# Seven mask rows in the score products and 32-wide triangles beside the values product, in place of full-width mask products, in the second layer's causal attention

## The chip, the cores and the metric

The kernel runs on one NeuronCore of a Trainium2 chip. The metric is the device time of one execution in microseconds (us), as the median of several runs. Profiles are of one execution each.

## The reference

The program computes four layers on 8 sequences of 256 tokens with 128 channels. Each layer is `x = x + attention(norm(x)) + ffn(norm(x))`. The change touches the second layer's attention (`L1`) and, in passing, a table for the third layer's. The second layer's attention, with 16 heads of 8 channels:

```python
q = _apply_rope(q)
k = _apply_rope(k)
scale = 1.0 / math.sqrt(HEAD_DIM)
att = jnp.einsum('bhqd,bhkd->bhqk', q, k) * scale
causal = jnp.tril(jnp.ones((Tx, Tx), dtype=bool))
att = jnp.where(causal[None, None], att, -jnp.inf)
att = jax.nn.softmax(att, axis=-1)
y = jnp.einsum('bhqk,bhkd->bhqd', att, v)
```

The third layer's decay table, of which the change moves two steps, is `Wmat = jnp.where((jj < ii)[None], w[:, None, None] ** e[None], 0.0) + jnp.eye(Q) * u[:, None, None]`, with `e = jnp.maximum(ii - jj - 1, 0)`.

## The kernel before

Every engine has its own instruction list, written out by hand; semaphores order them (`Steps` numbers the increments, and a `wait_ge` on `st.at("name")` waits for one of them). Nothing schedules: the order in the code is the order on the engine.

Queries and keys of the second layer are held as three bf16 parts each, so that a score product of 72 rows (`PR`, 9 combinations of parts times 8 channels) gives about f32 accuracy. SP packs them per sequence into one of four buffers (`qpk`, `kpk`, filled by `pack(b)`), after the buffer's last use four sequences earlier (`C{b-4}_3`).

The softmax needs each query's maximum before its exponential, so the scores are computed twice. Work goes in groups (b, u): sequence b, and u one of four sets of four heads.

- `scores(b, u)`, L1766: queries on partitions, into PSUM banks 0, 1 and 2 (n = 0, 1, 2). A full-width product of the identity with the mask table `causalb` writes the mask, the score products are added. Each bank's last product releases DVE (`S{b}_{u}_{n}`), which reduces the bank to negated maxima (`maxima`, L2030: one operation at L2035, two at L2040). The next group's product into that bank waits for that reduction.
- After a sequence's four groups, DVE's `split` (L2044) cuts the maxima into three bf16 parts, TensorE's `turn_max` (L1844) transposes them, ACT's `max_row` copies them, and SP's `shift(b)` writes them as three more rows (`NM`) beside the queries. Ones stand in these rows beside the keys; POOL's memsets of `ones_rows` (L2970, L2983) put them there, and `pack` waits for them.
- `turned(b, u)`, L1795: the same scores with keys on partitions, already less the maximum (75 rows), into banks 3 and 4 and then bank 5. Full-width mask products go first into banks 3 (L1806) and 5 (L1815). The increments `A{b}_{u}` and `C{b}_{u}` release ACT's exponentials e (L1986) and f (L1990). The next group's turned products wait for those.
- `values(b, u)`, L1822: the probabilities times the values, f32, with 32 weight columns each: four products go to four column groups of the array, first L1835 over 256, then L1839 over 128 columns. The order in the profile counts a f32 product as two records.

The main loop (L1907) does, for each b and u: turned(b, u), scores(b + 2, u), then a step of the output (`turn_max`, `turn_out`, `turn_back`), then the values of the group before, then at four places an output projection. So scores run two sequences ahead; those of sequences 0 and 1 stand before the loop, between the f32 products of the feed-forward network (`hidden`, L1726). For b = 6 and 7 there are no scores left.

On the side (`t2_act`, `t2_dve`), ACT makes the third layer's 16 decay tables during sequences 2 to 5, one per group, and DVE multiplies each by the table `before` (L2179) and adds the bonus (L2181).

## Time and profile before

| | |
|---|---|
| median of 3 runs | 831.89 us (830.59 to 832.25) |
| profiled execution, its own time | 824.48 us |
| its span, first to last instruction | 822.5 us |
| mean granted TensorE clock | 0.955 |
| TensorE busy | 726.9 us, 88% |
| DVE busy | 429.3 us, 52% |
| ACT busy | 314.4 us, 38% |
| second layer's attention loop | from about 395 to 499 us of the span |

The profiled execution is one, and shorter than the runs of the median. Busy time of an engine is an average over stages with different limits, so the stretch of the change has to be read by itself. "Idle before <-X" gives what ended an engine's wait; "issue" is a wait for nothing that the profile shows.

### The profile page before, as it was taken

What the parts mean: (1) busy time and instruction counts of PE and PEld (TensorE: products, weight loads), DVE (VectorE), ACT (ScalarE), POOL (GpSimd) and SP (SyncE); (2) the same over time, 40 slices, a digit from 0 to 9 for tenths busy, and PEclk for the clock granted to TensorE, in tenths of its full rate; (3) what the DMA queues carried; (4) which work ended last, traced back from release to release, by engine and by line L of the source; (5) the groups of instructions that cost most, each with busy time, mean ns of one, the idle gap of its engine ahead of it and who ended that gap; (6) DMA issues with size and microseconds to landing.
All of it is one profiled execution on the core that took longest, in us unless ns stands there. A gap on an engine that the chain in (4) does not pass through costs nothing.

```text
span 822.5 us, 12782 instructions
## 1 busy us (share of the span) xinstructions
PE 726.9 (88%) x4449; PEld 447.0 (54%) x4449; DVE 429.3 (52%) x1115; ACT 314.4 (38%) x643; POOL 216.7 (26%) x253
## 2 busy tenths in 40 slices
PE   5999899797899999999999997978999989719993
PEld 2544577343344444454677663646777736518882
DVE  1677354345322020443578832736666667727883
ACT  4342333523553332312566665442232355302220
POOL 0177000573600000002000001451222234744552
PEclk9999999999999999999999999988999999859996
DMA  9970200128937140103256106776675210112324
GB/s 348 423 178 26 65 13 27 55 48 104 305 88 133 33 77 20 32 20 68 39 87 106 16 3 284 235 197 105 117 140 114 45 52 17 53 51 62 83 66 159
DMA packets 83693, 84.16 MB, mean 102 GB/s; under 512 B 8321, under 2 KB 77978, under 8 KB 82736
## 3 DMA queue, kind: packets, MB, share of 16 engines
q1 hardware_dynamic: 77936, 73.40, 34.1%
q0 software_dynamic: 5696, 9.96, 5.7%
q8 instruction: 36, 0.59, 0.3%
q14 instruction: 25, 0.20, 0.1%
HBM read 52.99 MB, written 31.91 MB: 103 GB/s over the span
## 4 chain that ended last, share of the span: by engine, by line
PE 66%; DMA 9%; ACT 7%; DVE 6%; issue 5%; SPq 4%; POOL 3%; DVEq 0%; POOLq 0%; ACTq 0%
PE ps L1726 13%; DMA work<-xg 5%; PE ps L1019 3%; PE ps L1368 3%; POOL xg L881 3%; SPq L2356 3%; PE ps L1034 3%; PE ps L1035 3%; PE ps L1835 2%; PE ps L1131 2%; PE ps L1145 2%; PE ps L1133 2%; PE ps L1762 2%; PE ps L1810 2%; PE ps L1791 2%
## 5 line engine op out<-in xcount | busy, mean ns | idle before, releaser
L1726 PE MATMUL ps<-work,wb 128*128 128x512 f32 x256 | 112.3, 593 | 0.0
L1726 PEld LDWEIGHTS ps<-work,wb 128*128 128x128 f32 x256 | 47.7, 190 | 55.9 <-issue 55.8
L867 POOL DMA_INDIRECT xg<-work,slots x48 | 51.7, 1077 | 58.8 <-DVE work L676 35.5
L1951 ACT ACTIVATE work<-ps,cols 128x512 f32<-128x512 f32 x32 | 22.0, 686 | 94.3 <-PE ps L1726 94.3
L2602 ACT ACTIVATE work<-ps,work 128x128 f32<-128x128 f32 x96 | 27.4, 368 | 77.0 <-PE ps L2459 77.0
L892 POOL DMA_INDIRECT work<-yg,slots x32 | 32.8, 1024 | 80.5 <-DMA yg<-work 71.0
L1353 POOL DMA_INDIRECT yg<-work x39 | 38.1, 977 | 37.8 <-DVE work L1430 21.5
L2692 DVE TENSOR_TENSOR work<-ps,wb 128x512 f32<-128x512 f32 x64 | 41.9, 682 | 11.7 <-PE ps L2482 11.5
L1368 PE MATMUL ps<-work 128*128 128x128 f32 x312 | 44.8, 288 | 2.4 <-DVE work L1414 2.0
L1986 ACT ACTIVATE work<-ps 128x1024 f32<-128x1024 f32 x32 | 32.7, 1022 | 34.5 <-PE ps L1810 34.4
L2983 POOL MEMSET work<- 11x4096 bf16 x1 | 3.5, 3504 | 159.3 <-ACT work L1515 159.3
L2428 POOL DMA_INDIRECT yg<-work,wb x24 | 23.7, 989 | 81.1 <-DVE work L2683 81.1
L1368 PEld LDWEIGHTS ps<-work 128*128 128x128 f32 x312 | 39.1, 197 | 6.6 <-DVE work L1414 5.6
L2014 DVE SCALAR_TENSOR_TENSOR work<-ps,cols,work 128x512 f32<-128x512 f32 x16 | 11.7, 749 | 58.5 <-ACT work L1940 46.3
L2040 DVE TENSOR_REDUCE work<-ps 128x2 f32<-128x512 f32 x64 | 40.9, 682 | 0.0
L2035 DVE TENSOR_REDUCE work<-ps 128x4 f32<-128x512 f32 x32 | 22.1, 692 | 32.3 <-PE ps L1783 32.2
L1401 ACT ACTIVATE work<-ps 128x256 f32<-128x256 f32 x39 | 14.9, 383 | 62.8 <-PE ps L1368 62.8
L1048 ACT ACTIVATE work<-ps 128x512 f32<-128x512 f32 x32 | 19.0, 596 | 45.8 <-PE ps L1034 43.8
L1034 PE MATMUL ps<-xn,wa 128*128 128x512 f32 x64 | 33.5, 605 | 1.9 <-DVE work L1057 1.4
L881 POOL DMA_INDIRECT xg<-work,slots x32 | 31.4, 982 | 12.7 <-issue 9.1
L1035 PE MATMUL ps<-xn,wa 128*128 128x512 f32 x64 | 33.3, 603 | 0.0
L1179 DVE TENSOR_TENSOR work<-work,ps 128x320 f32<-128x320 f32 x32 | 15.6, 486 | 31.4 <-PE ps L1133 29.5
(386 smaller groups left out, 1635.4 us busy)
## 6 DMA issues: line engine op xcount, KB each, us to landing
wa<-in_w SPq DMA_DIRECT2D x1, 7680.0 KB, 21.9
xg<-work SPq DMA_DIRECT2D x3, 2145.0 KB, 15.9
wa<-in_w SPq DMA_DIRECT2D x1, 6144.0 KB, 18.6
work<-parts_k SPq DMA_DIRECT2D x30, 192.0 KB
work<-parts_r SPq DMA_DIRECT2D x24, 192.0 KB
wa<-parts_q SPq DMA_DIRECT2D x18, 192.0 KB
wa<-parts_k SPq DMA_DIRECT2D x18, 192.0 KB
parts_k<-work SPq DMA_DIRECT2D x24, 128.0 KB, 2.4
```

The costliest lines, as they stand in the source:

```text
L867: eng.indirect_dma_start(xg[L], bass.IndirectOffsetOnAxis(ap=slots[:, k, t:t + 1], axis=0), rows, None, bounds_check=SLOTS[L] - 1, oob_is_ ...
L881: eng.indirect_dma_start(xg[3], bass.IndirectOffsetOnAxis(ap=slots[:, k, t:t + 1], axis=0), xt[3][k][:, t, :], None, bounds_check=SLOTS[3] ...
L892: eng.indirect_dma_start(GOT[0][:, k * N + t * P:k * N + (t + 1) * P], None, yg[0], bass.IndirectOffsetOnAxis(ap=slots[:, k, t:t + 1], axi ...
L1034: eng.matmul(bank(n % 2), sf_w[SF_COL[n]][0], tile(xn, i), start=True, stop=True).then_inc(st.sem, 1)
L1035: eng.matmul(bank(2 + n % 2), sf_w[SF_COL[n]][1], tile(xn, i), start=True, stop=True).then_inc(st.sem, 1)
L1353: eng.indirect_dma_start(yg[3], bass.IndirectOffsetOnAxis(ap=x_to[3][k], axis=0), x_out[3][k], None, bounds_check=2 * N - 1, oob_is_err=Fa ...
L1368: mm = eng.matmul(ps[:, G3_BANK[m % 3], n * P:(n + 1) * P], x_w[3][m % 3][:, n * P:(n + 1) * P], x_T[3][m % 3], start=True, stop=True)
L1726: mm = eng.matmul(bank(H_BANK[o]), tern[nm][:, k * 512 + o * P:k * 512 + (o + 1) * P], src[k], start=(k == 0), stop=(k == 3))
L1986: eng.activation(pt0[u % 2].rearrange("p (j c q) -> p c j q", j=4, c=2), ps[:, 3:5, :].rearrange("p c (j q) -> p c j q", j=4), ACT.Exp)\
L2040: eng.tensor_reduce(nmx[b % 2][:, at:at + 5:4], ps[:, n, :].rearrange("p (h k) -> p h k", h=2), AX_X, ALU.max, negate=True).then_inc(st.se ...
L2602: a = eng.activation(x_h[2][m % 3][:, n * P:(n + 1) * P], ps[:, F2_BANK[m % 2], n * P:(n + 1) * P], ACT.Gelu, bias=x_b1[m % 3][:, n:n + 1])
L2692: eng.tensor_tensor(aT[g % 3], bank(S2_BANK[g % 2]), decay[:, n % 4 * T:(n % 4 + 1) * T], ALU.mult)\
```

## The change

The mask is cut into blocks of 32 by 32 (`TRI`). What lies wholly above the block diagonal is masked inside the score products: seven more rows (`MR`) beside queries and keys, with -1e30 where the query's block is before block r and 1 where the key's block is r. What is left are the triangles on the diagonal, which products with 32 weight columns add into the banks, four per bank part, one for each column group of the array.

Scores and turned scores now go first in their banks, bank by bank in turn; the triangles of all five bank parts (`causal_turned`, then `causal`) follow in one stretch, and directly behind them the values of the group before. The steps `turn_max`, `turn_out` and `turn_back` stand behind the values. The increments for DVE and ACT sit on the triangles.

The ten fixed rows beside queries and keys come by DMA from a new input `rows1`, issued on POOL's queue, in place of the memsets. In the third layer's table the factor `before` goes: the lag is 1e34 where it was 0, and DVE adds the bonus in sequences 6 and 7, two tables in a group.

```diff
+TRI = 32
+MR = SEQ // TRI - 1
+NM = 3
...
+        KEYS, ROWS = PR + MR, PR + MR + NM
+        pack_mem = [wa[0:ROWS, k * 4096:(k + 1) * 4096] for k in range(3)] + [work[0:ROWS, 0:4096]]
...
-            def scores(b, u):
-                qk, kk = qpk[b % 4][0:PR], kpk[b % 4][0:PR]
-                if u == 0:
+            def triangles(out, lhsT, rhs):
+                heads = out.shape[1]
+                for j in range(P // TRI):
+                    part = slice(j * TRI, (j + 1) * TRI)
+                    mm = eng.matmul(out[part, :, part], lhsT[:, part],
+                                    rhs[:, part].rearrange("p (o k) -> p o k", o=1).broadcast_to([P, heads, TRI]),
+                                    start=False, stop=True, skip_group_check=True)
+                mm.then_inc(st.sem, 1)
+            def scores(b, u, n):
+                qk, kk = qpk[b % 4][0:KEYS], kpk[b % 4][0:KEYS]
+                if (u, n) == (0, 0):
                     eng.wait_ge(packed1[b % 4], 96 * (b // 4 + 1))
                 hs = in_group(u)
-                for n in range(3):
-                    bk = ps[:, n, :]
-                    if (b, u) != (0, 0):
-                        eng.wait_ge(dv.sem, dv.at(f"m{b}_{u - 1}_{n}" if u else f"m{b - 1}_3_{n}"))
-                    else:
-                        eng.wait_ge(gd.sem, gd.at(f"h{NT - 1}_3"))
-                    if n == 0:
-                        eng.matmul(bk.rearrange("p (h k) -> p h k", h=4), identb,
-                                   causalb.rearrange("p (o k) -> p o k", o=1).broadcast_to([P, 4, P]),
-                                   start=True, stop=False, skip_group_check=True)
-                        for j, h in enumerate(hs):
-                            mm = eng.matmul(bk[:, j * P:(j + 1) * P], qk[:, h, 0:P], kk[:, h, 0:P],
-                                            start=False, stop=(j == 3), skip_group_check=True)
-                    else:
-                        o2 = bk.rearrange("p (h k) -> p h k", h=2)
-                        eng.matmul(o2[:, :, P:SEQ], identb,
-                                   causalb.rearrange("p (o k) -> p o k", o=1).broadcast_to([P, 2, P]),
-                                   start=True, stop=False, skip_group_check=True)
-                        for j, h in enumerate(hs[2 * n - 2:2 * n]):
-                            mm = eng.matmul(o2[:, j, :], qk[:, h, P:SEQ], kk[:, h, :],
-                                            start=False, stop=(j == 1), skip_group_check=True)
-                    mm.then_inc(st.sem, 1)
+                bk = ps[:, n, :]
+                if (b, u) != (0, 0):
+                    eng.wait_ge(dv.sem, dv.at(f"m{b}_{u - 1}_{n}" if u else f"m{b - 1}_3_{n}"))
+                else:
+                    eng.wait_ge(gd.sem, gd.at(f"h{NT - 1}_3"))
+                if n == 0:
+                    for j, h in enumerate(hs):
+                        eng.matmul(bk[:, j * P:(j + 1) * P], qk[:, h, 0:P], kk[:, h, 0:P],
+                                   start=(j == 0), stop=(j == 3), skip_group_check=True)
+                else:
+                    for j, h in enumerate(hs[2 * n - 2:2 * n]):
+                        eng.matmul(bk[:, j * SEQ:(j + 1) * SEQ], qk[:, h, P:SEQ], kk[:, h, :],
+                                   start=(j == 0), stop=(j == 1), skip_group_check=True)
+            def causal(b, u):
+                triangles(ps[:, 0, :].rearrange("p (h k) -> p h k", h=4), identb, causalb)
+                for n in (1, 2):
+                    triangles(ps[:, n, :].rearrange("p (h k) -> p h k", h=2)[:, :, P:SEQ], identb, causalb)
             def turned(b, u):
                 qk, kk = qpk[b % 4], kpk[b % 4]
                 if u == 0:
                     eng.wait_ge(shifted1[b % 4], 16 * NM * (b // 4 + 1))
-                before = f"{b}_{u - 1}" if u else f"{b - 1}_3"
                 if (b, u) != (0, 0):
-                    eng.wait_ge(ac.sem, ac.at("e" + before))
+                    eng.wait_ge(ac.sem, ac.at(f"e{b}_{u - 1}" if u else f"e{b - 1}_3"))
                 else:
                     eng.wait_ge(ac.sem, ac.at("mrow1"))
-                eyes = identb.rearrange("p (o q) -> p o q", o=1).broadcast_to([P, 4, P])
-                eng.matmul(ps[:, 3, :].rearrange("p (h q) -> p h q", h=4), causalb, eyes,
-                           start=True, stop=False, skip_group_check=True)
                 for c in range(2):
                     for j, h in enumerate(in_group(u)):
-                        mm = eng.matmul(ps[:, 3 + c, j * P:(j + 1) * P], kk[:, h, 0:P], qk[:, h, c * P:(c + 1) * P],
-                                        start=(c == 1 and j == 0), stop=(j == 3), skip_group_check=True)
-                mm.then_inc(st.sem, 1)
+                        eng.matmul(ps[:, 3 + c, j * P:(j + 1) * P], kk[:, h, 0:P], qk[:, h, c * P:(c + 1) * P],
+                                   start=(j == 0), stop=(j == 3), skip_group_check=True)
+            def turned_later(b, u):
+                qk, kk = qpk[b % 4], kpk[b % 4]
                 if (b, u) != (0, 0):
-                    eng.wait_ge(ac.sem, ac.at("f" + before))
-                eng.matmul(ps[:, 5, :].rearrange("p (h q) -> p h q", h=4), causalb, eyes,
-                           start=True, stop=False, skip_group_check=True)
+                    eng.wait_ge(ac.sem, ac.at(f"f{b}_{u - 1}" if u else f"f{b - 1}_3"))
                 for j, h in enumerate(in_group(u)):
-                    mm = eng.matmul(ps[:, 5, j * P:(j + 1) * P], kk[:, h, P:SEQ], qk[:, h, P:SEQ],
-                                    start=False, stop=(j == 3), skip_group_check=True)
-                mm.then_inc(st.sem, 1)
+                    eng.matmul(ps[:, 5, j * P:(j + 1) * P], kk[:, h, P:SEQ], qk[:, h, P:SEQ],
+                               start=(j == 0), stop=(j == 3), skip_group_check=True)
+            def causal_turned():
+                for k in (3, 5):
+                    triangles(ps[:, k, :].rearrange("p (h q) -> p h q", h=4), causalb, identb)
...
             for b in range(B + 1):
                 for u in range(4):
+                    if b + 2 < B:
+                        scores(b + 2, u, 0)
                     if b < B:
                         turned(b, u)
                     if b + 2 < B:
-                        scores(b + 2, u)
+                        scores(b + 2, u, 1)
+                    if b < B:
+                        turned_later(b, u)
+                    if b + 2 < B:
+                        scores(b + 2, u, 2)
+                    if b < B:
+                        causal_turned()
+                    if b + 2 < B:
+                        causal(b + 2, u)
+                    if u == 0 and b:
+                        values(b - 1, 3)
+                    if u and b < B:
+                        values(b, u - 1)
                     if u == 0 and 0 < b < B - 1:
                         turn_max(b + 1)
                     if u == 1 and b:
                         turn_out(b - 1)
                     if u == 2 and b:
                         turn_back(b - 1)
-                    if u == 0 and b:
-                        values(b - 1, 3)
-                    if u and b < B:
-                        values(b, u - 1)
                     if (b, u) in OUT_AT:
                         out_project(OUT_AT[b, u])
...
-                eng.tensor_scalar(lam, lam, 1e30, -1.0, ALU.min, ALU.mult).then_inc(st.sem, 1)
+                eng.tensor_scalar(lam, lam, 1e3, 1e-30, ALU.min, ALU.max).then_inc(st.sem, 1)
+                eng.wait_ge(st.sem, st.at("bound"))
+                eng.tensor_scalar(lam, lam, -1.0, None, ALU.mult).then_inc(st.sem, 1)
                 eng.tensor_scalar(lamc, lamc, 1e30, -1.0, ALU.min, ALU.mult).then_inc(st.sem, 1)
                 eng.wait_ge(st.sem, st.at("lamm"))
                 eng.tensor_scalar(expo, lam, tab("rev_j"), None, ALU.mult).then_inc(st.sem, 1)
-            if (b, u) in DECAY_AT:
-                n = DECAY_AT[b, u]
-                h = head2(n)
+            for n in BONUS_AT.get((b, u), ()):
                 dn = decay[:, n * P:(n + 1) * P]
                 eng.wait_ge(ac.sem, ac.at(f"d{n}"))
-                eng.tensor_tensor(dn, dn, tab("before"), ALU.mult).then_inc(st.sem, 1)
-                eng.wait_ge(st.sem, st.at(f"m{n}"))
-                eng.scalar_tensor_tensor(out=dn, in0=ident, scalar=col("u_bc", h), in1=dn, op0=ALU.mult, op1=ALU.add)\
-                   .then_inc(st.sem, 1)
+                eng.scalar_tensor_tensor(out=dn, in0=ident, scalar=col("u_bc", head2(n)), in1=dn, op0=ALU.mult,
+                                         op1=ALU.add).then_inc(st.sem, 1)
...
-            for m in ones_rows[0:3]:
-                eng.memset(m, 1.0).then_inc(ones_set, 1)
-            eng.wait_ge(ones_set, 3)
+            for m in fixed_rows[0:3]:
+                eng.dma_start(m, d["rows1"]).then_inc(rows_set, 16)
+            eng.wait_ge(rows_set, 16 * 3)
...
-            eng.memset(ones_rows[3], 1.0).then_inc(ones_set, 1)
-            eng.wait_ge(ones_set, 4)
+            eng.dma_start(fixed_rows[3], d["rows1"]).then_inc(rows_set, 16)
...
-    t["lag"] = np.maximum(q - j - 1, 0)
-    t["before"] = j < q
+    t["lag"] = np.where(j < q, q - j - 1, 1e34)
...
+    blk = np.arange(SEQ)[None, :] // TRI
+    r = np.arange(1, MR + 1)[:, None]
+    later = np.concatenate([(blk == r).astype(np.float32), np.ones((NM, SEQ), np.float32)])
+    sooner = np.concatenate([np.where(blk < r, np.float32(NEG), np.float32(0)), np.zeros((NM, SEQ), np.float32)])
+    both = np.stack([np.tile(v, (1, H)) for v in (sooner, later)], axis=1).astype(np.float32)
+    rows1 = (both.view(np.uint32) >> 16).astype(np.uint16).reshape(MR + NM, -1).view(np.float32)
```

TensorE's order in the main loop, in the second group of sequence 1 (b = 1, u = 1), from its first product up to `turn_out`; `c1_act` and `c1_dve` are the increments of ACT and DVE in this attention. Before:

```order
L1806 MATMUL ps<-bft 128x512 [waits c1_act]
L1810 MATMUL ps<-wa 128x128 x8
L1815 MATMUL ps<-bft 128x512 [waits c1_act]
L1818 MATMUL ps<-wa 128x128 x4
L1779 MATMUL ps<-bft 128x512 [waits c1_dve]
L1783 MATMUL ps<-work 128x128 x4
L1787 MATMUL ps<-bft 128x2x128 [waits c1_dve]
L1791 MATMUL ps<-work 128x256 x2
L1787 MATMUL ps<-bft 128x2x128 [waits c1_dve]
L1791 MATMUL ps<-work 128x256 x2
L1867 MATMUL ps<-tabs,work 128x128 [waits c1_act,g1_dve]
```

With the change (L1792 and L1796 are the scores, L1816 and L1825 the turned scores, L1774 the triangles, 12 with 128 columns and 8 with 64):

```order
L1792 MATMUL ps<-work 128x128 [waits c1_dve]
L1792 MATMUL ps<-work 128x128 x3
L1816 MATMUL ps<-wa 128x128 [waits c1_act]
L1816 MATMUL ps<-wa 128x128 x7
L1796 MATMUL ps<-work 128x256 [waits c1_dve]
L1796 MATMUL ps<-work 128x256
L1825 MATMUL ps<-wa 128x128 [waits c1_act]
L1825 MATMUL ps<-wa 128x128 x3
L1796 MATMUL ps<-work 128x256 [waits c1_dve]
L1796 MATMUL ps<-work 128x256
L1774 MATMUL ps<-bft 32x4x32 x12
L1774 MATMUL ps<-bft 32x2x32 x8
```

The five full-width products from `bft` are gone, and 20 narrow ones stand at the end; the waits for DVE and ACT that stood at the mask products stand at the score products.

The end of the same group and the start of the next. Before (L1867 is `turn_out`, L1835 and L1839 the values):

```order
L1791 MATMUL ps<-work 128x256 x2
L1867 MATMUL ps<-tabs,work 128x128 [waits c1_act,g1_dve]
L1867 MATMUL ps<-tabs,work 128x128 x3
L1835 MATMUL ps<-work,wa 32x256 [waits c1_act,c1_pool]
L1835 MATMUL ps<-work,wa 32x256 x3
L1839 MATMUL ps<-work,wa 32x128 x4
L1806 MATMUL ps<-bft 128x512 [waits c1_act]
L1810 MATMUL ps<-wa 128x128 x8
```

With the change (L1846 and L1850 are the values, L1878 is `turn_out`):

```order
L1774 MATMUL ps<-bft 32x4x32 x12
L1774 MATMUL ps<-bft 32x2x32 x8
L1846 MATMUL ps<-work,wa 32x256 [waits c1_act,c1_pool]
L1846 MATMUL ps<-work,wa 32x256 x3
L1850 MATMUL ps<-work,wa 32x128 x4
L1878 MATMUL ps<-tabs,work 128x128 [waits c1_act,g1_dve]
L1878 MATMUL ps<-tabs,work 128x128 x3
L1792 MATMUL ps<-work 128x128 [waits c1_dve]
L1792 MATMUL ps<-work 128x128 x3
```

The values stand right behind the triangles, and `turn_out` behind the values.

Ahead of the loop, where the scores of sequence 0 stand between the f32 products of the feed-forward network (L1726 before, L1729 after). Before:

```order
L1726 MATMUL ps<-work,wb 128x512 x3
L1779 MATMUL ps<-bft 128x512 [waits g1_dve,c1_packed0]
L1783 MATMUL ps<-wa 128x128 x4
L1787 MATMUL ps<-bft 128x2x128 [waits g1_dve]
L1791 MATMUL ps<-wa 128x256 x2
L1787 MATMUL ps<-bft 128x2x128 [waits g1_dve]
L1791 MATMUL ps<-wa 128x256 x2
L1726 MATMUL ps<-work,wb 128x512 [waits p1_dve0]
```

With the change:

```order
L1729 MATMUL ps<-work,wb 128x512 x3
L1792 MATMUL ps<-wa 128x128 [waits g1_dve,c1_packed0]
L1792 MATMUL ps<-wa 128x128 x3
L1796 MATMUL ps<-wa 128x256 [waits g1_dve]
L1796 MATMUL ps<-wa 128x256
L1796 MATMUL ps<-wa 128x256 [waits g1_dve]
L1796 MATMUL ps<-wa 128x256
L1774 MATMUL ps<-bft 32x4x32 x4
L1774 MATMUL ps<-bft 32x2x32 x8
L1729 MATMUL ps<-work,wb 128x512 [waits p1_dve0]
```

Here no values product stands beside the triangles; full-width f32 products come before and behind.

## Rows read from the trace of the kernel before

**Rows 1.** The page's first line.
```profile
span 822.5 us, 12782 instructions
```

**Rows 2.** Stretches: busy of each engine, granted clock, DMA share, GB/s.
```profile
330.00:395.00 65.00, 63.10 (x221) 31.05 (x222) 27.17 (x43) 17.11 (x27) 4.50 (x5) 1.00 0.18 36
...
421.00:434.00 13.00, 13.00 (x172) 9.22 (x171) 10.64 (x24) 8.40 (x15) 0.53 (x2) 1.00 0.56 91
...
482.00:493.00 11.00, 11.00 (x153) 6.85 (x150) 1.53 (x3) 8.11 (x12) 0.00 (x0) 1.00 0.01 2
```

**Rows 3.** Chain of waits, values products of sequences 1 and 2: start, us.
```profile
416.32 0.57 PE ps L1835 x8
...
419.43 0.57 PE ps L1835 x8
...
422.59 0.57 PE ps L1835 x8
...
426.14 0.57 PE ps L1835 x8
...
429.47 0.57 PE ps L1835 x8
```

**Rows 4.** Timeline of TensorE in one group: start, us until the last result.
```profile
423.31 0.39 PE L1806 MATMUL ps<-bft 128*128 128x512 bf16 x1
423.54 0.61 PE L1810 MATMUL ps<-wa 75*128 75x128 bf16 x8
423.99 0.38 PE L1815 MATMUL ps<-bft 128*128 128x512 bf16 x1
...
425.54 0.60 PE L1867 MATMUL ps<-tabs,work 128*128 128x128 f32 x4
426.07 0.64 PE L1835 MATMUL ps<-work,wa 128*32 128x256 f32 x8
...
426.86 0.39 PE L1806 MATMUL ps<-bft 128*128 128x512 bf16 x1
```

**Rows 5.** Chain of waits ahead of the loop, masks of sequence 0.
```profile
345.40 0.22 PE ps L1779
...
345.84 0.11 PE ps L1787
...
346.51 0.43 PE ps L1726
```

**Rows 6.** Line L1839 in a window of 0.03 us, 422.97 to 423.00.
```profile
L1839 PE MATMUL ps<-work,wa x4: 272/273/273, 423.0 to 423.0; 128*32 128x128 f32 x4
```

**Rows 7.** Timeline of DVE, three reductions after a wait.
```profile
421.91 0.69 DVE L2035 TENSOR_REDUCE work<-ps 128x4 f32<-128x512 f32 x1 [0.34 <-PE ps L1783]
422.52 1.28 DVE L2040 TENSOR_REDUCE work<-ps 128x2 f32<-128x512 f32 x2
```

**Rows 8.** Timeline, the last split's end and TensorE's wait for it.
```profile
474.45 0.19 DVE L2056 TENSOR_TENSOR work<-work 128x32 bf16<-128x32 f32 x1
...
474.69 0.12 PEld L1855 LDWEIGHTS ps<-bft,work 128*96 128x96 bf16 x1 [0.83 <-DVE work L2056]
```

**Rows 9.** Timeline of ACT, one group's exponentials.
```profile
491.80 1.02 ACT L1986 ACTIVATE work<-ps 128x1024 f32<-128x1024 f32 x1 [0.35 <-PE ps L1810]
492.71 0.59 ACT L1990 ACTIVATE work<-ps 128x512 f32<-128x512 f32 x1
```

**Rows 10.** Chain of waits, values products in sequence 7, no scores left.
```profile
480.57 0.57 PE ps L1835 x8
...
482.58 0.57 PE ps L1835 x8
```

**Rows 11.** SP's issues for sequences 4 and 2; the second's time to landing.
```profile
405.24 0.81 SPq L1559 DMA_DIRECT2D wa<-parts_q  x1
...
411.23 1.82 SPq L1568 DMA_DIRECT2D wa<-work  x3
```
```profile
DMA to landing us min/median/max: 4.4/4.7/4.8
```

52 lines of the change are left out of this document (28 added, 24 removed).

## Prediction

> **What bounds the kernel now.** I read the page's head for the span [rows 1], then the table of stretches [rows 2]. In the second layer's attention TensorE is busy in every microsecond, at a granted clock of 1.00 (2.4 GHz); DVE is busy 10.64 us of 13 and ACT 8.40. So TensorE paces it. I then read the chain of waits for the period of one group [rows 3]: from values product to values product 3.11 us in a plain group, 3.16 when the maxima are turned too, 3.55 with four transposes of the result (`turn_out`), 3.33 with the two of `turn_back`; 13.15 us per sequence.
>
> The timeline of one such group shows what it is made of [rows 4]. Each mask product takes the time that its columns take: L1806 starts at 423.31 and L1810 at 423.54, so 0.22 us for 512 columns. The eight products of L1810 end at 423.99: 0.055 us per 128 columns. An f32 record of 512 columns takes 0.43 [rows 5], so 0.107 per 128. The values stretch runs from 426.07 to 426.86, 0.79 us; two passes over 256 and two over 128 columns are 0.64 of it, and 0.15 passes until the full-width weights can load again. Before it, four f32 transposes of 128 columns from 425.54 should end at 425.97, and the stretch starts at 426.07: 0.10 us to enter narrow tiles.
>
> **What the change takes away.** Per group five mask products: three of 0.22 and two of 0.11 us [rows 4, 5], with their gaps 0.89 us. In a group without scores two of them, 0.445.
>
> **What it adds.** Twenty products of 32 weight columns: three sets of four with 128 columns, two sets of four with 64. No bf16 product of that width is in the trace. Bounds: if a set's four tiles run together, a 128-column set costs one stream of 0.055 and a 64-column one 0.03; if each waits for the one ahead, four times that. The nearest row is the narrow f32 product: four of L1839 with four sets of weights all start at 423.0 [rows 6], and the eight L1835 records at 426.07, of 256 columns and so at least 0.11 us of stream each, are through in 0.64 [rows 4]. I take sets that overlap: 3 x 0.055 + 2 x 0.03 = 0.225 us, against 0.90 if they do not. Since the triangles stand next to the values, which are just as narrow, the loop still enters and leaves narrow tiles once per group. TensorE's own group becomes 3.11 - 0.89 + 0.225 = 2.45 us.
>
> A rule speaks against this. In rows: if each of the 20 starts came half a 128-column product (0.027 us) after the last, the triangles would cost 0.54, not 0.225; the row with four starts in one tenth of a microsecond [rows 6] contradicts it, but for f32, where each start has long streams behind it. The Trainium skill, "TensorE: Matmul & The Clock Gate", in "Wait — 56ns, not 53.3ns?", says start-to-start never falls below about 25 ns however few columns. That is rival C below.
>
> **A new wait.** The increments that release DVE and ACT now come from the triangles, behind all score products. So DVE gets its three banks at once, at the group's end, and has to reduce them before the same banks are written again. Counted from the start of the scores into the last bank: two products 0.22, entering narrow tiles 0.10, two turned sets 0.11, the first score set 0.02 until its last start, 0.22 for that product to end, 0.04 until DVE starts, 1.89 for three reductions (421.91 to 423.80 [rows 7]), 0.05 from DVE's end to TensorE's start (474.64 to 474.69 [rows 8]): 2.65 us. The banks are not doubled, so a plain group cannot be shorter: **2.65, not 2.45**. The exponentials give less: their loop, with e at 1.02 and f after 0.91 + 0.59 [rows 9], needs 2.5.
>
> DVE keeps room: it loses the 16 `before` products, and the bonus goes to sequences 6 and 7, where no maxima stand. Only `split`, four small operations of 0.19 [rows 8] with gaps, about 0.85, reaches past the 0.75 us that DVE idles in a plain group: 0.10 once per sequence. Queued behind the late banks are the reciprocal and `ytok`, which wait for `turn_out` anyway.
>
> So a sequence of four groups: 2.65 + (2.45 + 0.44 = 2.89) + (2.45 + 0.22 = 2.67) + 2.75 = 10.96 us against 13.15, 2.19 less.
>
> **The sum.**
> - Sequences 1 to 4: 4 x 2.19 = -8.8.
> - Sequence 0: its first group has no values (3.11 - 0.88 = 2.2 before) but DVE's 2.65 after, +0.45; three groups at -0.46: -0.9 with rounding.
> - Sequence 5, three groups: 3.16 + 3.55 + 3.33 - (2.65 + 2.89 + 2.67) = -1.8.
> - Ahead of the loop's first such wait, three masks of 0.22 and one of 0.11 go: -0.8.
> - Sequences 6 and 7 have no scores. A plain group is 2.01 us before [rows 10]. After, f's loop binds: later scores 0.22, entry 0.10, first set 0.02, end 0.22, handover 0.04, e 0.91, f 0.59, handover 0.05 = 2.15. TensorE alone would need 2.01 - 0.445 + 0.11 = 1.68 plus extras. So plain groups lose 0.14; the three with an output projection keep the whole 0.33; the others lie between: -1.2 in all. And the 0.83 us in which TensorE waited for the last split [rows 8] goes, since `turn_max` now stands behind the values: -0.8.
> - Before the loop (sequences 0 and 1, eight groups between full-width f32 products; 1.11 us each [rows 5]): masks 0.445 go, triangles 0.115 come, and here narrow tiles are entered and left anew, 0.10 + 0.10 to 0.15: -0.1 each, -0.9.
>
> Together -15.2 us: a span of 807.3 against 822.5 [rows 1]. The profiled execution took 824.5 with what lies around the span; the median of the runs shown is 831.9, 7.4 above. I take the difference from the median: **816.7 us**.
>
> **Costed at nothing, and their cover.** SP: `pack` of sequence 4 is issued when sequence 0's last f scores end, 405.24, and its `shift` lands about 4.7 us after an issue ending near 413 [rows 11], 12 us at most after the start. Sequence 2 used it at 419.43 + 0.79 = 420.2, 15.0 us after the issue [rows 3, 11]; now one sequence of 10.96 plus 1.25 from the last f scores to the next turned ones, 12.2. It just fits; a sequence under about 10.7 would wait for it. POOL: three loads of rows stand in place of three memsets, long before the packed keys are read; the fourth replaces a memset that `pack(3)` waits for, whose keys are read only in the loop's second sequence. If a load took what a `shift` takes, 4.7 [rows 11], that cover holds. The 32 score products of more rows stream as many columns. DVE's second bound on lambda: one small operation.
>
> **Rivals.**
> - A, as above: 816.7, its own range 814 to 820. **0.50.**
> - B, TensorE stays the bound (reductions start sooner than I count, or the handovers overlap): sequence 2.45 + 2.89 + 2.67 + 2.45 = 10.46, 0.5 less, in 5.75 sequences -2.9, and 0.5 at the first group: 813. For it: only 0.20 us separates the two loops. Against: DVE's 1.89 is three rows' work and the transfers of rows 11 stand near. **0.14.**
> - C, starts spaced: TensorE's group 2.77, DVE's loop +0.17 = 2.82; sequence 11.9, +1.0 in 5.75 sequences, +0.9 in the last two, +1.6 ahead of the loop: +8, so 825. With half of it, 821. **0.22.**
> - D, slower: tiles of a set do not overlap. Triangles cost 0.90 against masks of 0.89, so the loop gains nothing; ahead of it 0.46 + 0.22 against 0.445, +1.8; in the last two sequences f's loop is 2.30 against 2.01, +1.2, less the 0.8 stall; the start gives 0: about +2.5, 834. It decides once a 128-column set costs over 0.20 us. Rows 6 speak against it. **0.05.**
> - E, the change does less in time than in work since something else waits (a late shift, a lower clock after thinner TensorE work, 1.00 in all rows of this stretch now [rows 2]): 822 to 833. **0.09.**
>
> **How the numbers follow.** The likeliest is A. Range 811.5 to 825.5: B's and C's values lie in it, half of E and D outside. What a measurement can tell from no change is 0.2%, 1.7 us. Faster by more than that: A, B, C and part of E, 0.90; same 0.04; slower 0.06.
>
> **What would show it.** In the profile after: a plain group at 2.65 and, in it, waits of TensorE on DVE of 0.1 to 0.25 us before the scores, where none stood; the triangles' first starts four at a time; DVE idle before its first reduction and never between the three; sequences 6 and 7 with TensorE waiting on the exponentials, 2.15 per plain group; no 0.8 us wait at the last `turn_max`. Wrong: groups of 2.8 and more with TensorE never waiting (C), of 3.1 (D), a wait on a transfer at a sequence's first group (E).

## The result and the profile after

| | before | after |
|---|---|---|
| median, run side by side | 832.07 us (830.59 to 833.31) | 818.75 us (815.76 to 820.96) |
| profiled execution, its span | 824.48, 822.5 us | 820.39, 818.4 us |
| TensorE busy | 726.9 us, 88% | 715.8 us, 87% |
| DVE busy | 429.3 us | 421.0 us |
| mean granted clock | 0.955 | 0.949 |

The ratio on record is 0.9855, with a 95% interval of 0.9827 to 0.9883: faster by about 12 us (the two medians above are 13.3 apart). Forecast were 816.7 us, 0.9817 of the time shown. The profiled execution of the kernel before lies 7.6 us under its median, that of the kernel after 1.6 over its own, so this pair of profiles is only 4.1 us apart. The same kernel measured again (first experiment) gave 0.9875 [0.9825, 0.9925].

The stretches of the kernel after, to be read against [rows 2]; the second is one sequence of the loop, the third lies in sequences 6 and 7:

```profile
core 0: us, PE busy (x) PEld busy (x) DVE busy (x) ACT busy (x) POOL busy (x), PEclk, DMA share, GB/s
330.00:395.00 65.00, 63.13 (x294) 30.16 (x295) 24.20 (x43) 17.09 (x27) 1.53 (x5) 1.00 0.19 39
416.00:427.00 11.00, 10.81 (x254) 8.11 (x244) 8.89 (x18) 8.31 (x16) 0.53 (x2) 1.00 0.69 113
474.00:485.00 11.00, 10.52 (x187) 6.96 (x185) 5.07 (x17) 8.37 (x14) 0.00 (x0) 1.00 0.01 3
```

TensorE is no longer busy in every microsecond, and the DMA share rises from 0.56 to 0.69, since the same packing falls into less time. One plain group on TensorE (start, us to the last result), against [rows 4]:

```profile
401.67 0.39 PE L1796 MATMUL ps<-wa 79*128 79x256 bf16 x2
401.99 0.41 PE L1774 MATMUL ps<-bft 128*32 128x128 bf16 x20
402.23 0.61 PE L1846 MATMUL ps<-work,wa 128*32 128x256 f32 x8
402.67 0.39 PE L1850 MATMUL ps<-work,wa 128*32 128x128 f32 x8
403.15 0.40 PE L1792 MATMUL ps<-wa 79*128 79x128 bf16 x4
...
404.35 0.39 PE L1796 MATMUL ps<-wa 79*128 79x256 bf16 x2
```

From the last scores (L1796) at 401.67 to those at 404.35 it is 2.68 us. All twenty triangles take 0.24 us (401.99 to 402.23). DVE in the same groups, against [rows 7]:

```profile
402.40 0.69 DVE L2060 TENSOR_REDUCE work<-ps 128x4 f32<-128x512 f32 x1 [0.79 <-PE ps L1774]
403.01 1.28 DVE L2065 TENSOR_REDUCE work<-ps 128x2 f32<-128x512 f32 x2
405.08 0.69 DVE L2060 TENSOR_REDUCE work<-ps 128x4 f32<-128x512 f32 x1 [0.79 <-PE ps L1774]
```

DVE idles 0.79 us before its first reduction and not between the three; its period is 2.68 too. TensorE's weight load for the next scores waits for DVE's first reduction:

```profile
403.15 0.23 PEld L1792 LDWEIGHTS ps<-wa 79*128 79x128 bf16 x4 [0.36 <-DVE work L2060]
```

The chain of waits goes through it, with 0.02 and 0.05 us of handover on either side:

```profile
402.06 0.32 PE ps L1774 x17
402.38 0.02 issue
402.40 0.70 DVE work L2060
403.11 0.05 issue
403.15 0.40 PE ps L1792 x4
```

Here are all periods, from one values stretch (L1846) to the next, in us. The last row, "small p.", is the experiment "Small packs" below, in which transfers hardly disturb the loop:

```
number    1-4                   5-8                    9-12                   13-16
before    3.11 3.11 3.17 3.55   3.33 3.11 3.17 3.55   3.33 3.11 3.17 3.55   3.33 3.11 3.17 3.55
after     2.68 2.68 2.68 2.68   2.92 2.83 2.68 2.68   2.92 2.70 3.50 2.68   2.92 2.70 2.68 2.68
small p.  2.68 2.68 2.68 2.68   2.92 2.82 2.68 2.68   2.92 2.70 2.68 2.68   2.92 2.70 2.68 2.68
number    17-22                           23-31
before    3.33 3.11 3.17 3.55 3.33 3.11   2.92 2.45 3.18 2.00 2.95 2.44 2.23 2.00 1.84
after     2.92 4.36 4.53 3.45 2.92 2.70   2.11 2.27 3.03 2.18 2.60 2.27 2.17 2.18 1.81
small p.  2.92 2.70 2.68 2.68 2.92 2.70   2.11 2.27 3.03 2.19 2.60 2.27 2.17 2.19 1.81
```

An undisturbed sequence is 2.92 + 2.70 + 2.68 + 2.68 = 10.98 us. Period 6 (2.83) is longer than 2.70 with small packs too, which was not traced. Three more things in the loop after aren't part of the pattern, and these are gone with small packs: period 11, period 18, and 19 with 20. Together they cost 5.1 us. TensorE's timeline at the first two:

```profile
428.00 0.38 PE L1792 MATMUL ps<-wa 79*128 79x128 bf16 x4 [0.19 <-DMA wa<-parts_k]
429.04 0.45 PE L1816 MATMUL ps<-work 82*128 82x128 bf16 x5 [0.65 <-DMA work<-work]
...
449.52 0.41 PE L1774 MATMUL ps<-bft 128*32 128x128 bf16 x19
451.42 0.21 PE L1774 MATMUL ps<-bft 128*32 128x64 bf16 x1 [1.49 <-issue]
```

At 428 to 429 TensorE waits 0.19 us for sequence 5's packing (the scores run two sequences ahead) and then 0.65 us for sequence 3's shifted maxima. At 449.9 it stands for 1.49 us between the nineteenth and the twentieth triangle, where the program has no wait. The table of stretches around it:

```profile
445.00:449.00 4.00, 4.00 (x77) 3.32 (x78) 3.66 (x8) 2.88 (x7) 0.00 (x0) 1.00 0.85 131
449.00:452.00 3.00, 1.51 (x36) 0.94 (x37) 1.74 (x4) 2.08 (x4) 0.00 (x0) 0.86 0.01 1
451.00:458.00 7.00, 6.58 (x79) 4.33 (x79) 3.55 (x9) 2.61 (x5) 0.46 (x2) 0.51 0.01 2
```

And of the DMA queues in 448.80 to 450.20 the line of the instructions (packets, MB, share), which from 440.6 to 448.8 does not appear:

```profile
q8 instruction: 1, 0.02, 5.6%
```

The last packing ends at 449 (DMA share 0.85, then 0.01). The block of instructions, 16 KB, is under way from 448.88 to 450.14 us in the trace, and TensorE goes on 1.28 us after that. The same distance, 1.26 to 1.52 us, lies between a block's end and TensorE's restart at all eleven stops of this kind, the long and the short ones, in this trace and those of the experiments below. This ties the end of the stop to the block. The queue's line doesn't name the engine that the block is for, so that TensorE waits for its own instructions is inferred from this distance. Behind the standstill the granted clock is at its lower level, 1.2 GHz, from 451.2 to 458.0, which makes periods 19 and 20 together 2.6 us longer.

Ahead of the loop, the chain for one group of sequence 1 after the change, against [rows 5]:

```profile
371.44 0.23 PE ps L1792 x4
371.66 0.44 PE ps L1796 x4
372.10 0.23 PE ps L1774 x12
372.33 1.06 PE ps L1729 x2
```

Before, the next two f32 products at the same place:

```profile
372.75 0.86 PE ps L1726 x2
```

Scores and masks took 1.11 us (345.40 to 346.51). After, they take 0.89, and the next two products 1.06 instead of 0.86: 0.20 of the 0.22 won is lost on going back to full-width tiles.

### The profile page after: what moved, and what is told of

The parts are those of the page before. It is cut to its first block, busy times and chain, and to the rows that moved or that the text cites. A ratio compares the mean times of both kernels' runs of the same rounds, so it can differ in the third digit from the quotient of the medians.

```text
span 818.4 us, 13727 instructions
## 1 busy us (share of the span) xinstructions
PE 715.8 (87%) x4929; PEld 440.9 (54%) x4929; DVE 421.0 (51%) x1100; ACT 313.7 (38%) x643; POOL 204.8 (25%) x253
## 4 chain that ended last, share of the span: by engine, by line
PE 61%; DMA 11%; ACT 7%; DVE 6%; issue 6%; SPq 4%; POOL 4%; DVEq 0%; POOLq 0%; ACTq 0%
PE ps L1729 14%; DMA work<-xg 6%; SPq L2381 3%; PE ps L1022 3%; PE ps L1037 3%; POOL xg L884 3%; PE ps L1038 3%; PE ps L1134 2%; PE ps L1148 2%; PE ps L1136 2%; DMA yg<-work 2%; PE ps L1371 2%; PE ps L1816 2%; PE ps L1765 2%; PE ps L1796 2%
## 5 line engine op out<-in xcount | busy, mean ns | idle before, releaser
L1729 PE MATMUL ps<-work,wb 128*128 128x512 f32 x256 | 113.0, 595 | 0.0
L1729 PEld LDWEIGHTS ps<-work,wb 128*128 128x128 f32 x256 | 47.7, 190 | 56.1 <-issue 55.8
L2060 DVE TENSOR_REDUCE work<-ps 128x4 f32<-128x512 f32 x32 | 22.1, 692 | 37.3 <-PE ps L1774 37.3
L1022 PE MATMUL ps<-work,wa 128*128 128x512 f32 x64 | 31.9, 607 | 0.0
```

Source lines behind the costliest of these rows:

```text
L1022: eng.matmul(bank(SF_BANK), sf_w[SF_COL[n]][2], sf_h[n % 3], start=unit_first(n), stop=unit_last(n))\
L1729: mm = eng.matmul(bank(H_BANK[o]), tern[nm][:, k * 512 + o * P:k * 512 + (o + 1) * P], src[k], start=(k == 0), stop=(k == 3))
```

## The experiments

Each kernel differs from the changed kernel by the edit shown or named. Ratios are to the kernel before, run beside it, with their 95% interval. Since repeated medians of one kernel differ by some us, the readings are made on traces.

**The changed kernel again.** No edit.

> The changed kernel once more, for a second trace. Theory 1 (the bank loop): plain groups of the attention loop at 2.68 us again, the sequences of groups at about 10.9, and a ratio of about 0.985. Three things in the first trace took time beside that: 0.9 us of waiting for the shift of sequence 3, 1.5 us in which TensorE stood between two triangles with nothing to wait for, and 6.8 us at the 1.2 GHz level right behind, about 2.7 us of loss. Theory 2 (these belong to the change): the late shift comes again within 0.5 us of that size, and the standstill and the low clock too. Rival (accidents of one execution): the late shift comes again, since it is order and transfer time, but the standstill and the low clock do not.

816.39 us, 0.9875 [0.9825, 0.9925]. Every plain period is 2.68 again. Period 11 is 3.14; the standstill comes at the same triangle, with the clock drop behind it:

```profile
448.52 0.41 PE L1774 MATMUL ps<-bft 128*32 128x128 bf16 x19
450.43 0.21 PE L1774 MATMUL ps<-bft 128*32 128x64 bf16 x1 [1.50 <-issue]
```

**One reduction more.**

```diff
-                        eng.tensor_reduce(nmx[b % 2][:, at:at + 5:4],
+                        for last in ((False, True) if n == 2 else (True,)):
+                            op = eng.tensor_reduce(nmx[b % 2][:, at:at + 5:4] if last
+                                                   else spare[:, 8 * b + 2 * u:8 * b + 2 * u + 2],
```

> The third of a group's three reductions is done once more, into a buffer that nobody reads: 0.6 us more for DVE in each group, nothing for TensorE or ACT. If the loop through DVE's three reductions binds the plain group, all of it shows: 2.68 becomes 3.25 to 3.3, and the run is 12 to 14 us longer. Rival, that TensorE's own list or the exponentials bind, with DVE about 0.1 us away: at most the part beyond the slack shows, 2.68 becomes 3.2 or less; if DVE is far from binding (its idle time in the group is 0.75 us), nothing shows.

830.34 us, 1.0003 [0.9973, 1.0033]. The plain period is 3.28, 0.60 more than 2.68, which is one reduction's step in DVE's timeline (start to start 414.00, 414.59, 415.19), and TensorE waits for it. DVE:

```profile
414.00 0.68 DVE L2067 TENSOR_REDUCE work<-ps 128x2 f32<-128x512 f32 x1
414.59 0.68 DVE L2067 TENSOR_REDUCE spare<-ps 128x2 f32<-128x512 f32 x1
415.19 0.68 DVE L2067 TENSOR_REDUCE work<-ps 128x2 f32<-128x512 f32 x1
```

TensorE, the last scores' product:

```profile
412.65 0.39 PE L1797 MATMUL ps<-work 79*128 79x256 bf16 x2 [0.50 <-DVE work L2067]
```

All of it shows: the loop through DVE binds. That TensorE has the period (rival B) is refuted.

**Every triangle twice.**

```diff
-                for j in range(P // TRI):
+                for j in [j for _ in range(2) for j in range(P // TRI)]:
```

> Each set of four triangles is issued twice (the mask is added twice, the result is the same). Theory of sets that run together: 0.235 us more per stretch of triangles on TensorE, of which the three sets ahead of the first reduction's release, 0.17 us, are on the reductions' loop: a plain group of 2.85 instead of 2.68, +4 to +6 us in all. Rival with starts spaced half a stream: +0.54 in TensorE's list, plain groups of 3.0 and above, +12. Rival without overlap: +0.9, plain group 3.5, +20. The standstill: by place in TensorE's list it comes five to six groups earlier, by the transfers at the same group.

825.77 us, 0.9932 [0.9894, 0.997]. The plain period is 2.84, +0.16, as the three sets on DVE's loop would have it. Forty triangles take 0.46 us (407.37 to 407.83), so twenty more cost 0.22 to 0.23:

```profile
407.37 0.64 PE L1774 MATMUL ps<-bft 128*32 128x128 bf16 x40
407.83 0.61 PE L1846 MATMUL ps<-work,wa 128*32 128x256 f32 x8
```

Spaced starts (C) and tiles one after the other (D) are refuted. Period 18, 2.97, has no standstill of 1.5 us. Two shorter stops, shown as waits of 0.30 and 0.26 for nothing, stand at 435.07 and 445.48; they make periods 11 and 14 0.75 and 0.43 us longer. Their restarts too come 1.5 and 1.3 us after the end of an instruction block.

**Full-width masks in the triangles' place.**

```diff
-                for j in range(P // TRI):
-                    part = slice(j * TRI, (j + 1) * TRI)
-                    mm = eng.matmul(out[part, :, part], lhsT[:, part],
-                                    rhs[:, part].rearrange("p (o k) -> p o k", o=1).broadcast_to([P, heads, TRI]),
-                                    start=False, stop=True, skip_group_check=True)
+                mm = eng.matmul(out, lhsT, rhs.rearrange("p (o k) -> p o k", o=1).broadcast_to([P, heads, P]),
+                                start=False, stop=True, skip_group_check=True)
```

> Everything of the change stays (seven mask rows, new order, masks in one stretch next to the values) but each set of four triangles becomes one full-width mask product, in the same place. TensorE's stretch of masks should take 3 x 0.22 + 2 x 0.11 = 0.88 us instead of 0.235. If the order itself were what shortened the group, the plain group would stay near 2.68. My theory, that the narrow width is worth it: the first reduction is released after three full products instead of three sets, +0.5 us on its loop, so a plain group of 3.15 to 3.3 where the changed kernel has 2.68, the loop 13 to 15 us longer and the run near 831, about the kernel before. The one standstill of TensorE (1.5 us within the eighteenth values period): if it belongs to a place in TensorE's list of instructions, it comes some five groups later here, since 15 fewer instructions stand in each group; if it belongs to what the transfer engines do then, it stays at the same group.

828.64 us, 0.9984 [0.9954, 1.0014]: no faster than before. The plain period is 3.10, under the 3.15 to 3.3 that I expected from DVE's loop, and TensorE waits nowhere in it:

```profile
404.10 1.03 PE L1772 MATMUL ps<-bft 128*128 128x512 bf16 x5
405.06 0.64 PE L1843 MATMUL ps<-work,wa 128*32 128x256 f32 x8
```

The five masks take 0.96 us with entering narrow tiles (404.10 to 405.06) where the triangles take 0.24. So rows and order alone bring nothing in a plain group (3.10 against 3.11 before); the narrow width brings it. There is no late transfer and no standstill.

**The score banks' triangles first.** `causal(b + 2, u)` ahead of `causal_turned()`, with the names of the increments in the same order.

> The three score triangles before the two turned ones, so DVE is released 0.11 us sooner and ACT some 0.1 later. Theory 1 (a plain group is the loop over banks and DVE, 2.68): a plain group drops to 2.57 to 2.62, about 14 such groups give 1 to 1.5 us, ratio to the kernel before 0.2% lower than the changed kernel's. Rival (TensorE's own work is the bound): plain groups stay at 2.68, the time does not move. In sequences 6 and 7 nothing changes.

816.6 us, 0.9886 [0.9843, 0.9929]. Against both expectations, the plain period is 2.77, longer than 2.68, although DVE is released earlier. TensorE now waits for the exponential e, whose bank is ready later. ACT:

```profile
402.75 1.02 ACT L2011 ACTIVATE work<-ps 128x1024 f32<-128x1024 f32 x1 [1.25 <-PE ps L1774]
```

TensorE, which starts the turned scores (L1816) 0.06 us after e's end at 403.77, and 0.50 instead of 0.24 after the first scores:

```profile
403.33 0.40 PE L1792 MATMUL ps<-wa 79*128 79x128 bf16 x4
403.83 0.62 PE L1816 MATMUL ps<-wa 82*128 82x128 bf16 x8
```

The edit releases DVE 0.11 earlier and e 0.12 later (the sets of 0.057 and 0.03 us that change places). So in the changed kernel e's loop is about 2.77 - 0.12 = 2.65, an estimate, and DVE's 2.68: they lie together. The 2.5 that I gave the exponentials was too low. TensorE's standstill is there too (period 18 is 4.48), with no clock drop behind it.

**Mixed order.** Triangles of bank 3, then of bank 0, then 5, 1, 2. And in sequences 6 and 7 the first turned bank gets its full-width mask first, and its scores release e themselves:

```diff
-                        causal_turned()
-                        causal(b + 2, u)
+                        causal_turned(3)
+                        causal(0)
+                        causal_turned(5)
+                        causal(1)
+                        causal(2)
```

> Two edits of order. (1) In sequences 0 to 5 the triangles of the first score bank stand in front of those of the third turned bank: first turned bank, first score bank, third turned bank, the other two. The first reduction is released one set (0.057 us) earlier, the exponential e at the same time as in the changed kernel, f a little later, which waits for e anyway. By the loop through DVE the plain group goes from 2.68 to 2.62; if the exponentials' loop is as long as DVE's, it stays at 2.68. (2) In sequences 6 and 7 the mask of the first turned bank is a full-width product again, in front, and the turned scores of the first two banks release e themselves, ahead of the third bank's scores. TensorE has 0.16 us more per group, but e no longer waits for the third bank, whose scores wait for f: if f's loop binds there, a plain group goes from 2.17 to 1.85 to 1.95; if TensorE binds, it stays or grows by 0.1. Together -1 to -3 us if both hold.

815.72 us, 0.9805 [0.9746, 0.9864]. The first edit holds: plain periods of 2.62, in which DVE idles 0.06 less:

```profile
397.55 0.69 DVE L2072 TENSOR_REDUCE work<-ps 128x4 f32<-128x512 f32 x1 [0.73 <-PE ps L1774]
...
400.17 0.69 DVE L2072 TENSOR_REDUCE work<-ps 128x4 f32<-128x512 f32 x1 [0.73 <-PE ps L1774]
```

Many are 2.64 to 2.66 for a reason that I didn't trace. The second edit shortens every other group (1.95 for 2.27) and lengthens those between (2.27 for 2.11, 3.16 for 3.03): 20.35 us for the last nine, against 20.63. The late shift (period 11 is 3.21), the standstill (1.63) and the clock drop behind it are in this profile too.

**Mixed order, mask first in u = 1 and 3 alone.**

> As the mixed order, but in sequences 6 and 7 the full-width mask in front and e's early release stand only in the groups u = 1 and u = 3. In the mixed order those four groups became 0.32, 0.11, 0.31 and 0.10 shorter than in the changed kernel, and the other four 0.16, 0.13, 0.16 and 0.12 longer. If the longer ones are bound by TensorE's own list, which the full-width mask lengthens by 0.16, they now return to the changed kernel's periods (2.11, 3.03, 2.60, 2.17) and the nine last periods sum to 19.8 us, against 20.35 in the mixed order and 20.62 in the changed kernel. If they are longer because f's loop takes back what the group ahead gained, they stay where they are, and the sum stays near 20.2. The sequences ahead stay as in the mixed order, plain groups 2.62 to 2.66, and the run is 14 to 18 us under the kernel before, ratio 0.979 to 0.984.

816.06 us, 0.9852 [0.9813, 0.9891], above the range that I gave. The groups without the mask did return to 2.11, 3.00, 2.60 and 2.14, which fits the theory that TensorE's own list had lengthened them. But the four with it are all 2.31, the sum 20.88, and both theories missed it. The mask product writes e's bank, so it waits for the e of the group ahead, which is released late again:

```profile
474.03 0.39 PE L1817 MATMUL ps<-bft 128*128 128x512 bf16 x1 [0.43 <-ACT work L2026]
```

So an early release helps only if the group ahead has one too; I have this from the wait, not from a run of its own. The plain 2.62 of sequences 0 to 5 stands. Period 11 is 3.68. In place of the one long standstill there are two short ones, shown as 0.37 and 0.36, at 437.69 and 449.75; periods 14 and 18 are 0.54 and 0.53 us longer by them. Up to sequence 5 TensorE's list is that of the mixed order, whose standstill was 1.63: its length is not fixed by the list alone. By its time neither mixed kernel is shown to be faster than the changed one: the intervals overlap.

**The shifts on POOL's queue** instead of SP's, behind POOL's copies of the values.

> The shifts go out on POOL's queue, right after the value copies, so they no longer queue behind the pack of two sequences later. Theory 2 (late shift is queueing): the wait of TensorE before the first turned scores of sequence 3 goes, 0.9 us less. Rival (the shift is late because the transfer engines are full, whatever queue it is in): landing stays over 5 us, but it is issued some 5 us sooner than the pack's end only if the maxima are there; as in the first trace they are copied about a microsecond before SP's issue, so the gain would be under 0.5 us.

818.67 us, 0.9908 [0.987, 0.9946]. Period 11 is still 3.44. On POOL's queue the three issues took 0.50 us each, and the last landed 6.8 us after its start. SP's queue is not why the shift is late. The standstill is there too (1.49), this time with no clock drop behind it (period 19 is 2.47).

**Both of these together.**

> Both edits, scores' triangles first and shifts on POOL's queue. Theory 1 and 2 together: 1 to 1.5 us from the loop and 0.9 from the shift, about 2 us or 0.25% under the changed kernel; since shorter groups bring the next pack nearer, a wait for the pack of a sequence could stand in the shift's place and eat half of it. Rival (neither is the bound): no difference beyond 0.1%.

817.31 us, 0.9911 [0.9877, 0.9945]; periods as with the score banks first, 2.84 for period 11, and a standstill of 1.31 (period 18 is 4.25). With score banks first, and so with a slower loop, the shift is in time on either queue.

**Small packs.** The packing of sequences 4 to 7 carries 4 of 16 heads; for the other twelve the scores use what an earlier sequence left there.

```diff
+                hh = H if b < 4 else 4
...
-                    eng.dma_start(qpk[a][rows], pd1["q"][r:r + 3, :, :, b * SEQ:(b + 1) * SEQ]
+                    eng.dma_start(qpk[a][rows, 0:hh], pd1["q"][r:r + 3, :, 0:hh, b * SEQ:(b + 1) * SEQ]
```

> The transfers that pack queries and keys of sequences 4 to 7 carry only 4 of 16 heads, so the scores of these sequences use old data in the other twelve; the number of transfers, the waits and all engine work are as in the changed kernel. If the standstill of TensorE within the eighteenth values period comes from a block of instructions that lands late behind these transfers (it landed just when they ended), it is gone: that period goes from 4.36 to 2.68. The wait for the shifted maxima of sequence 3 (period 3.50, 0.65 us of waiting) goes too, to 2.68, if it lands late because the transfer engines are full. Then the loop's end comes 2.5 us earlier, 4 to 5 if the clock drop behind the standstill stays away as well. If the standstill belongs to TensorE's list of instructions alone, it stays at the same group, 1.5 us.

816.86 us, 0.9865 [0.9811, 0.992]. Late shift, standstill and the clock drop in the loop are gone (the table above): from the first values to the last it is 80.99 us, against 86.10. TensorE passes the old place of the standstill without a stop, while the DMA share is low. The stretch:

```profile
445.00:452.00 7.00, 6.81 (x138) 5.31 (x136) 5.78 (x12) 4.82 (x10) 0.00 (x0) 1.00 0.04 7
```

The timeline there:

```profile
449.38 0.41 PE L1775 MATMUL ps<-bft 128*32 128x128 bf16 x20
449.62 0.61 PE L1847 MATMUL ps<-work,wa 128*32 128x256 f32 x8
```

The shift's three transfers land in 1.8 to 1.9 us here, in 4.7 to 5.8 in the changed kernel. So late shift and standstill both need full transfer engines. But the time of the run is no better than the changed kernel's. In this profile the clock drops behind the loop instead, twice for 6.8 us:

```profile
486.00:492.80 6.80, 5.82 (x8) 2.15 (x7) 0.75 (x1) 2.48 (x3) 0.00 (x0) 0.50 0.79 289
499.60:506.40 6.80, 5.93 (x26) 5.96 (x27) 1.34 (x5) 1.47 (x3) 3.07 (x7) 0.50 1.00 434
```

**The third layer's table as before** the change: DVE multiplies by `before` and adds the bonus in sequences 2 to 5.

> The third layer's decay table is built as before the change: DVE multiplies each of the 16 tables by the mask and adds the bonus during sequences 2 to 5, 0.28 + 0.35 us per group. DVE idles 0.79 us in a plain group of the changed kernel, so plain groups stay at 2.68; in the one group per sequence where DVE also splits the maxima (0.85) the work no longer fits: 1.89 + 0.85 + 0.6 + handovers is 3.4 to 3.5, where 2.7 to 2.9 stands now, +0.5 to +0.7 in each of four sequences, +2 to +3 us in all, less where it goes to sequences 6 and 7 now. Rival, that DVE's reductions do not bind and the split group has room: no group longer by over 0.1.

816.44 us, 0.9888 [0.9841, 0.9934]. Periods 10 and 22 are 3.10 where 2.70 stood, 12 and 16 are 3.14 where 2.68 stood, 14 is 2.86; over the loop 1.9 us, spread over more groups than I expected, less in each. DVE's room, which I had named as cover, is real: moving the table's steps kept about 1.9 us of the gain. The time of the run doesn't show this; it is read from periods alone. The standstill is 1.00 us here, with no clock drop behind it.

**Full-width masks ahead of the loop.**

> Ahead of the loop only, the masks of sequences 0 and 1 are full-width products (0.445 us per group) in place of twelve narrow triangles, at the same place; in the loop nothing differs. I predicted 0.1 us less per group from the narrow ones (0.445 against 0.115 and 0.2 to 0.25 for entering and leaving narrow tiles). From the changed kernel's trace I now read 0.02 to 0.1: the eight groups together 0.2 to 0.5 us longer here. If entering and leaving cost nothing, each group would be 0.33 longer here, 2.6 in all; if they cost over 0.33, each is shorter here.

817.65 us, a single execution. From the first f32 product of the feed-forward network to the first turned scores it is 168.91 us, 168.75 in the changed kernel: the eight groups win 0.16 us together, 0.02 each. What bears on the standstill: 72 matmuls fewer stand ahead of the loop, TensorE's list in the loop is the same, and the standstill is gone (period 18 is 2.70; 19 is 3.06, with a wait of 0.21 for a late shift). With the changed kernel's own list at a slower pace (one reduction more) it was absent as well. So neither the place in the list nor the full transfer engines alone make it.

## Why the prediction was right, and where it was off

**What binds.** The step that turned the forecast from 2.45 to 2.65 for a plain group is right: 2.68 measured, with waits on DVE, and the added reduction shows its full 0.60. The sequence came out at 10.98 us for 10.96. That agreement is closer than its parts: three of the four groups were 0.03 us longer than forecast, and the 0.10 for DVE's `split` never showed (2.68 for 2.75). In the same step "the exponentials give less: their loop needs 2.5" was wrong; the runs put it at about 2.65.

**The triangles.** Overlapping sets, 0.225 us for all twenty, measured 0.24. The rule of the Trainium skill ("TensorE: Matmul & The Clock Gate", "Wait — 56ns, not 53.3ns?") would have made them about 0.5 us, an estimate from its 25 ns per start. Twenty starts within 0.24 us contradict it for tiles in different column groups; the four of a set start within 0.01 us.

**The terms of the sum**, from the traces of before, after and small packs:

- Sequences 0 to 5 were forecast at -12.0 from the first values stretch on (8.8, 1.35 for three groups, 1.8). Undisturbed, periods 1 to 22 sum to 60.36 for 71.98: -11.6.
- The loop's start: -0.8 and +0.45 forecast, from first turned scores to first values -0.2 measured (4.31 to 4.12 us).
- Sequences 6 and 7: -0.8 for the stall is right (period 23 went from 2.92 to 2.11). The -1.2 for the rest is mis-sized: -0.6. Plain groups are 2.18 for 2.15 forecast, but I let the three groups with a projection keep the whole 0.33: 2.95 became 2.60, but 3.18 only 3.03, and 1.84 only 1.81.
- Ahead of the loop: -0.9 forecast, -0.2 measured (168.96 to 168.75). The triangles themselves were sized at 0.115 and the switch at 0.2 to 0.25; entering, triangles and leaving cost 0.43 against the masks' 0.44.

Without disturbance this makes -13.4 us of the forecast -15.2.

Of the terms costed at nothing, POOL's first three loads of rows took 9.2 to 13.9 us to land, beside large transfers, and not the 4.7 that I had allowed for. It stayed hidden: the feed-forward products behind them start at 226.68 us, for 226.71 before. The fourth load landed in 4.3.

**The part that I gave too little.** Rival E had "a late shift, a lower clock after thinner TensorE work". Both came, beside A and not instead of it: +0.8 and +2.6 us in this profile, and with them a standstill of 1.5 (1.7 in its period) that I had not thought of. For the shift, "It just fits" was the step that failed: 12.0 us from the packing's first issue to the landing, against 12.2. The chain of waits at sequence 3:

```profile
422.50 0.63 SPq L1571
423.13 0.04 issue
423.18 5.82 DMA work<-work
```

It landed at 429.00, 12.83 us after the packing's first issue at 416.17, so the mis-sized term is the 12.0. My 4.7 us to landing was the shortest of the shifts that run beside a packing. The same shift of sequence 3 took 5.5 to 5.7 us in the kernel before already:

```profile
work<-work SPq DMA_DIRECT2D x3, 8.0 KB, 5.6
```

There it landed 11.99 us after its packing's first issue, since its last issue started earlier than that of my row (6.37 us after the first, not 7.22). In the changed kernel the three landings took 4.7 to 5.8 us, hardly longer, but one of the three issues took 1.37 us, where the others took about 0.6. Of the 0.84 us between 11.99 and 12.83, 0.64 is the later start of the last issue and 0.20 its landing. Why that issue was stretched is open; on POOL's queue none was, and the shift was about as late. The latest issue and the slowest landing of the trace before, taken together, give 7.22 + 5.67 = 12.9 us for the loop's shifts and would have shown the risk.

**How much of the agreement is luck.** In the pair of profiles 13.4 less 5.1 is what the loop's end shows: the last values stand at 485.65 instead of 493.98, 8.3 earlier. The medians are 13 us apart, and 11 where the kernel was measured again. So the mechanism is shown and sized on the periods; that the median came within 2.1 us of the forecast is in part luck: the 5.1 us of disturbance was not in the sum, and the scatter around the loop is as large. The first values stretch stands between 394.8 and 405.0 us in the 14 profiles, which differ ahead of it by next to nothing in their code.

**Open.** In 11 of 13 profiles with a changed loop the clock drops between 484 and 509 us for 3.4 to 13.6 us; in the one profile of the kernel before it doesn't. What a drop there costs can be read from the start of the last values to the first product of the next layer (L2259 after, L2234 before). That stretch is 20.4 us in the three profiles without a drop (the kernel before, the old table, score banks first with POOL's queue), 21.6 to 22.1 in the five with one of 3.4 us, 22.7 to 23.0 in the four with one of 6.8, and 25.9 in the two with two of 6.8 (small packs, and the score banks first). One of the 20.4 has the whole changed loop, so the change doesn't always bring the drop on; whether it makes it likelier was not settled. It also tells where the gain of small packs went in its profile: its loop is 5.1 us shorter than the changed kernel's, and the stretch behind it about 4 longer, by its two drops.

From the first product of the next layer to the end, the pair of profiles differs by 2.7 us against the change (310.8 for 308.1). All 14 profiles lie between 306.3 and 312.1 there, and changed kernels at both ends, so that difference lies within the scatter.

## What to carry to other kernels

When a change shortens the bounding engine's list, count every loop that passes through a buffer: from the write, over the reader, back to the next write. The longest sets the period, and it can be one that bound nothing before. The next one may lie close behind, here at about 2.65 against 2.68, so that moving the release from one to the other wins nothing. And a loop that gets a sixth shorter moves the same bytes in less time: transfers that were hidden, those of the instructions too, come into view one by one. When you cost such a cover, take the latest issue and the slowest landing that the trace has for that transfer, not the one row at hand.

## What the chip showed that was not expected

- TensorE can stand in the middle of a run of matmuls with nothing to wait for. It did so for 1.0 to 1.6 us in seven profiles, always in the eighteenth period, when packing had filled the transfer engines (a DMA share of 0.85 in the changed kernel's trace), and for less in two others (every triangle twice; mixed order with the mask first in u = 1 and 3), two stops each. Each of the eleven stops ended 1.26 to 1.52 us after an instruction block of 16 KB had landed. With small packs, with one reduction more, with full masks in the loop, or with 72 matmuls fewer ahead there was none, nor in the kernel before. How far ahead the chip fetches was not measured.
- Four narrow bf16 products in four column groups overlap: twenty in 0.24 us. But leaving narrow tiles for full-width f32 ones cost 0.20 us.
- The clock fell to its lower level behind that standstill in three of the seven profiles and not in the others. The changed kernel had the drop in both its profiles; with the shifts on POOL's queue, where TensorE's list is the same and the standstill as long, there was none, and the loop was 2.6 us shorter by that.
